# Six-stage transformer pair: the mixing layer's third query-key group made before the loop, its residual rows kept in memory meanwhile

## The chip, the core and the metric

The kernel runs on one core of a Trainium2 chip. The metric is the device time of one execution in microseconds (us). The core has a matrix engine, TensorE (PE in the profile; PEld is its weight load), a vector engine (DVE), a scalar engine (ACT), GpSimd (POOL), and SyncE (SP), which only issues transfers here. The engines run their own instruction streams and meet at semaphores. TensorE writes to PSUM, which has eight banks; everything else lies in SBUF or in the chip's main memory.

## What is computed

The reference runs six stages over 2048 rows (4 sequences of 512) of width 256. The change touches the fourth, the mixing layer, and of it only this part:

```python
xn1 = layernorm(x, ln1_g, ln1_b)
pot = xn1 @ w_pot + b_pot
gamma = softplus(pot[..., 1]) + GAMMA_FLOOR
x = x + bk_core_diag(V, gamma) @ w_bk + b_bk      # V = pot[..., 0]
xn2 = layernorm(x, ln2_g, ln2_b)
q, k, v = split(xn2 @ w_qkv + b_qkv)              # 8 heads of 64
# per step t and head:
W = exp(-gamma_t * DT) * W + ETA * outer(k_t, v_t)
out_t = q_t @ W
x = x + out @ w_out + b_out
xn3 = layernorm(x, ln3_g, ln3_b)
x = x + gelu(xn3 @ w_ff1 + b_ff1) @ w_ff2 + b_ff2
```

`bk_core_diag` is a diagonal of an inverse by continued fractions, forward and backward along each sequence: a long row of small dependent steps.

## The kernel before

All of `mixer_core` is written out by hand, one program for each engine; nothing reorders it. Rows are handled in 16 tiles of 128 (t = 0 to 15) and in four groups of four tiles, 512 rows each (j = 0 to 3). `QK` has room for the queries and keys of two groups; the group with an even j uses the first half, the one with an odd j the second.

The query-key products need the second layer norm, and that needs the continued fractions. The kernel gets around this by linearity. It multiplies the weights with the rows of the first normalisation, which are there early, into "raw" products, and adds later a correction: a product of a small matrix `KT` (72 rows) with per-row terms `C` (72 x 2048). Each raw product is made in split precision: three matrix products (`products`, L158 to L160), of high with high, high with low and low with high parts, for each half of the contraction. So one block of 128 features for one group costs six matmuls of 512 columns, and a group has eight such blocks.

What stands where, before the change:

- **Front.** DVE normalises, PE transposes, ACT copies into `XT` (L2984), and in between makes the high part of the weights (`high_weights`, L2976); DVE makes the low part (`low_qkv`, L3137). `high_rows` (ACT) and `low_rows` (DVE) split `XT` into `hi` and `lo`, group by group in the order of `ROWS`. DVE takes up the potentials (L3150) when a transfer of them has landed.
- **Raw products** of groups 1 and 0: `raw(n)`, n = 0 to 15, on PE; ACT moves each from PSUM to `QK` (`keep_raw`, L3027). DVE at the same time runs the continued fractions; a small transfer through the SP and GpSimd queues (`gather_matrices`, L2543) feeds its scan (L3232 on).
- **The room.** After `raw(15)`, 32 one-column matmuls (L2796) and the products of `values(0)`, PE waits for the chain on DVE: for `am_ready` (two small matmuls, L2849), then for `c_ready` (L2803, `turn_terms`: the terms turned into `C`).
- **Head of the loop.** PE makes `correct(n)` (L2819), one matmul of 512 columns for a feature block of a group; DVE adds it into `QK` with `fix(n)` (L3340). Eight of group 0 and two of group 1 are ahead of `scores(0)`; two more follow in each of t = 1, 2, 3.
- **The loop** over t. PE: `values(t)` (its last matmul is L2858), `project(t-2)` (ends with L2881), `scores(t)` (L2892), `keys(t)` (L2906), `turn(t-3)` (L2941), `read_out(t-1)` (L2922, L2925, L2929). DVE: `values` (L3346), the fixes, `add_out` (L3380), `masked` (L3354), `normalize`, `keep_low`, `update`. `keys(t)` writes the bank that `project(t-2)` used, so it waits until `add_out(t-2)` has read it. GpSimd makes `QS` (L2675).
- **Groups 2 and 3** are made whole inside the loop: `group(2)` ahead of `values(8)` and `group(3)` ahead of `values(12)`, each 8 blocks of six products and one correction (L2831), which ACT copies into `QK` (L3067).

## Time and profile before

| | us |
|---|---|
| median of 3 runs | 1740.44 (1740.4 to 1746.12) |
| the profiled execution | 1742.43 |
| its span (first to last instruction) | 1740.7 |
| the mixing layer in it, from its first load to the start of the feed-forward part | 800.6 to 1052.2 |
| first `raw` product / last one kept | 836.7 / 861.2 |
| first turned terms (`turn_terms(0)`) | 878.3 |
| `scores(0)` | 888.4 |

### The profile page before, as it was taken

Reading aid. Unit: us, or ns where it says so; the run is one execution under the profiler, and the core shown is the slowest. Engines: PE = TensorE matmul, PEld = TensorE weight load, DVE = VectorE, ACT = ScalarE, POOL = GpSimd, SP = SyncE. Lnnn points to the kernel's source line nnn. Section 1 sums busy time; section 2 is a strip of 40 time slices with the busy share of each in tenths; the row PEclk is TensorE's granted clock in tenths of the full one; section 3 lists DMA queues with packets and bytes.
Section 4 is the critical chain, followed back from the end, with each engine's and each line's share of the span. In section 5 each row is a group of like instructions: output and inputs, shape, how many; then the busy total and the mean of one; then the engine's idle time right before and its main releaser. Section 6 shows DMA issues by size and latency. Waiting matters only on the chain. (4 is left out here: it accounts for less than half of the span.)

```text
span 1740.7 us, 29569 instructions
## 1 busy us (share of the span) xinstructions
PE 1466.5 (84%) x10630; PEld 1220.3 (70%) x10630; DVE 1047.7 (60%) x2026; ACT 892.2 (51%) x1585; POOL 947.7 (54%) x763
## 2 busy tenths in 40 slices
PE   5888888899977876994879997985884999999994
PEld 1567567577864665992668887973673888888883
DVE  6768878779967864536776454458747332322224
ACT  4888798799934643653712235535443422222231
POOL 0599699799936843962021135030533639593871
PEclk8889999999988996997979998988895999999997
DMA  3000101011021027523000000030025522242144
GB/s 138 18 34 25 49 26 49 25 50 49 26 74 39 2 82 237 186 76 128 2 1 25 1 2 1 1 90 10 2 87 188 161 56 99 85 144 84 55 152 172
DMA packets 54779, 118.81 MB, mean 68 GB/s; under 512 B 14262, under 2 KB 35132, under 8 KB 47216
## 3 DMA queue, kind: packets, MB, share of 16 engines
q1 hardware_dynamic: 45904, 84.00, 14.2%
q0 software_dynamic: 8576, 32.91, 5.7%
q8 instruction: 91, 1.49, 0.4%
q14 instruction: 48, 0.39, 0.1%
q10 hardware_dynamic: 160, 0.02, 0.0%
HBM read 92.41 MB, written 24.43 MB: 67 GB/s over the span
## 5 line engine op out<-in xcount | busy, mean ns | idle before, releaser
L878 POOL TENSOR_TENSOR HC<-H,CB 128x512 f32<-128x512 f32 x256 | 321.4, 1282 | 75.6 <-DVE H L786 62.6
L604 ACT ACTIVATE UT<-DTXT,BT 128x512 f32<-128x512 f32 x256 | 181.9, 712 | 29.3 <-PE ps L452 28.8
L452 PE MATMUL ps<-ident,UT 128*128 128x128 f32 x1024 | 166.2, 288 | 30.0 <-DVE H L786 15.9
L452 PEld LDWEIGHTS ps<-ident,UT 128*128 128x128 f32 x1024 | 123.4, 147 | 92.7 <-DVE H L786 40.9
L614 ACT ACTIVATE dA<-DT,nA 128x512 f32<-128x512 f32 x256 | 181.8, 712 | 1.8 <-DVE H L786 1.7
L786 DVE TENSOR_TENSOR_SCAN H<-dA,ps 128x512 f32<-128x512 f32 x128 | 151.9, 1211 | 47.7 <-PE ps L452 37.7
L786 DVE TENSOR_TENSOR_SCAN H<-dA,HL,ps 128x512 f32<-128x512 f32 x128 | 157.4, 1267 | 23.3 <-PE ps L452 20.9
L461 PE MATMUL ps<-ident,HC 128*128 128x128 f32 x1024 | 158.2, 283 | 9.0 <-POOL HC L878 7.8
L2323 DVE TENSOR_TENSOR f_XN<-f_XN,ps 128x1024 f32<-128x1024 f32 x39 | 47.6, 1221 | 153.1 <-PE ps L160 153.1
L461 PEld LDWEIGHTS ps<-ident,HC 128*128 128x128 f32 x1024 | 123.8, 146 | 15.0 <-POOL HC L878 14.6
L158 PE MATMUL ps<-f_W,f_DIT 128*128 x312 | 127.5, 408 | 1.8 <-issue 1.8
L160 PE MATMUL ps<-f_W,f_DIT 128*128 x312 | 124.2, 398 | 0.0
L159 PE MATMUL ps<-f_W,f_DIT 128*128 x312 | 123.5, 396 | 0.0
L2029 POOL TENSOR_TENSOR f_W<-f_stage,f_zeros 128x2048 fp32r<-128x2048 f32 x18 | 64.9, 3605 | 83.0 <-POOLq L2019 82.5
L2316 DVE TENSOR_TENSOR f_HT<-ps,f_HT 128x512 fp32r<-128x512 f32 x78 | 50.2, 685 | 97.0 <-ACT f_HT L2190 96.9
L158 PE MATMUL ps<-f_W,f_HT 128*128 x312 | 88.3, 283 | 1.7 <-issue 1.7
L159 PE MATMUL ps<-f_W,f_HT 128*128 x312 | 88.2, 283 | 0.0
L160 PE MATMUL ps<-f_W,f_HT 128*128 x312 | 87.5, 280 | 0.0
L2031 POOL TENSOR_TENSOR f_W<-f_stage,f_W 128x2048 fp32r<-128x2048 f32 x18 | 83.1, 4618 | 1.4
L2675 POOL TENSOR_TENSOR h_QS<-mix_QK,h_EB 128x512 f32<-128x512 f32 x16 | 20.6, 1287 | 109.2 <-PE ps L2925 64.5
L2196 ACT ACTIVATE f_XN<-ps 128x1024 f32<-128x1024 f32 x39 | 40.0, 1027 | 76.3 <-PE ps L160 76.3
L1080 POOL TENSOR_TENSOR a_PN<-a_SC,a_th 128x1232 f32<-128x1232 f32 x16 | 38.4, 2415 | 69.0 <-DVE a_told L1387 62.4
(626 smaller groups left out, 4134.6 us busy)
## 6 DMA issues: line engine op xcount, KB each, us to landing
CB<-m_c_rows SPq DMA_DIRECT2D x16, 1024.0 KB, 4.7
f_w<-in_f_w SPq DMA_DIRECT2D x16, 1024.0 KB, 5.2
f_stage<-in_f_w POOLq DMA_DIRECT2D x15, 1024.0 KB, 5.1
f_stage<-in_f_w SPq DMA_DIRECT2D x9, 1024.0 KB, 7.1
f_xn_rows<-f_XN SPq DMA_DIRECT2D x8, 512.0 KB, 12.3
f_W<-f_y_rows SPq DMA_DIRECT2D x8, 512.0 KB, 7.5
f_rows_in<-f_DI SPq DMA_DIRECT2D x23, 128.0 KB, 2.0
f_DI<-f_rows_in SPq DMA_DIRECT2D x23, 128.0 KB, 2.2
```

The lines of the kernel that those rows point to most:

```text
L158: pe.matmul(out, ah, bh, start=first, stop=False)
L159: pe.matmul(out, ah, bl, start=False, stop=False)
L160: return pe.matmul(out, al, bh, start=False, stop=last)
L452: ins = pe.transpose(PS[4 + G % UR][:, t * P:(t + 1) * P], UT[:, n % 2, t, c * P:(c + 1) * P], g.ident[:, :])
L461: ins = pe.matmul(PS[t][:, c * P:(c + 1) * P], HC[:, G % YR, t * P:(t + 1) * P], g.ident[:, :], start=False, stop=(u == NU - 1), is_transp ...
L604: act.activation(UT[:, N % 2, t, :], DTXT[:, k % 2, t, :], ACT.Copy, scale=BT[:, k % 2, t, n:n + 1]).then_inc(ut_ready, 1)
L614: act.activation(dA[:, G % AR, :], DT[:, k % 2, c, :], ACT.Exp, scale=nA[:, c, n:n + 1]).then_inc(da_ready, 1)
L786: dve.tensor_tensor_scan(H[:, G % HR, :], dA[:, G % AR, :], PS[4 + G % UR][:, :], first, ALU.mult, ALU.add).then_inc(h_ready, 1)
L878: pool.tensor_tensor(HC[:, y, :], H[:, s, :], CB[:, n // 4 % CR, n % 4, :], ALU.mult).then_inc(hc_ready, 1)
L2029: pool.tensor_tensor(hi, stage[:, q, :], zeros[:, 0:1].to_broadcast([P, PART]), ALU.add).then_inc(hi_ready, 1)
L2031: pool.tensor_tensor(lo, stage[:, q, :], hi.bitcast(F32), ALU.subtract).then_inc(lo_ready, 1)
L2316: dve.tensor_tensor(HT[:, 1, (k - 1) % 2, 4 * hf:4 * hf + 4, :], PS[7 if hf else 4][:, :].rearrange("p (c n) -> p c n", c=4), HT[:, 0, (k ...
```

## The change

Group 2's raw products move out of the loop. `raw(n)` for n = 16 to 23 stands in `values(0)`: five blocks ahead of the wait for `am_ready`, three between the two small matmuls and the wait for `c_ready`. ACT keeps them in the room of the residual rows `X`, since both halves of `QK` are taken. So `X` is first stored to main memory (four transfers of 512 KB on the SP queue, after the bias loads and ahead of the matrix gather), and it is loaded back once all fixes are made. `group(2)` is gone; `group(3)` stays.

Corrections are cut by half groups of 256 rows: one `correct(n)` is now two matmuls of 256 columns for two feature blocks, in one bank, and one `fix(n)` adds both. There are 24 instead of 16, placed by `FIXED_AT`: six in t = 0 (four of them ahead of `scores(0)` by its wait), then 3, 4, 3, and two in each of t = 4 to 7. From the seventh on, `correct(n)` waits for `fix(n-2)`. The turning of the fourth group's terms moves to t = 1.

In the front, DVE takes over the high part of the weights (`split_qkv`) and the first two high rows (`high_first`) from ACT; `high_rows(2)` and `low_rows(2)` move from after the raw products, and from t = 4, to before the scan.

```diff
-        TERMS = (3, 5, 6, 7)
+        THIRD = (3, 1, 5, 7)
+        TERMS = (3, 6, 7, 6)
+        FIXED_AT = [(4, 5), (6, 7, 8), (9, 10, 11, 12), (13, 14, 15), (16, 17), (18, 19), (20, 21), (22, 23)] + [()] * (NT - 8)
-        def wait_group(eng, j):
-            if j < 2:
-                eng.wait_ge(qk_fixed, 8 * (j + 1))
+        def wait_group(eng, t):
+            if t < 3 * GT:
+                eng.wait_ge(qk_fixed, 4 * (t // 2 + 1))
...
             # SyncE, after the bias loads
+                s.wait_ge(x_read, 1)
+                for q in range(4):
+                    s.dma_start(x_rows[:, q * 1024:(q + 1) * 1024], g.X[:, 4 * q:4 * q + 4, :].rearrange("p t d -> p (t d)")).then_inc(x_kept, 16)
                 s.wait_ge(ones_ready, 2)
                 s.wait_ge(mm_ready, 1)
                 gather_matrices(s, 0)
...
+                s.wait_ge(qk_fixed, 24)
+                for q in range(4):
+                    s.dma_start(g.X[:, 4 * q:4 * q + 4, :].rearrange("p t d -> p (t d)"), x_rows[:, q * 1024:(q + 1) * 1024]).then_inc(x_back, 16)
...
             # TensorE, correct(n)
+                    pair, i = n // 4, n % 4
+                    cols = slice(pair * 256, (pair + 1) * 256)
+                    if n < 6:
                         bank = FIX[n % 4]
...
+                        bank = 1 - n % 2
+                        pe.wait_ge(qk_fixed, n - 1)
...
+                    if n >= 16:
+                        pe.wait_ge(c_kept, 3)
+                        pe.wait_ge(lo_ready, n // 2 - 7)
+                    for f in (2 * i, 2 * i + 1):
+                        ins = pe.matmul(PS[bank][:, f % 2 * 256:f % 2 * 256 + 256], KT[:, f * P:(f + 1) * P], C[:, cols],
+                                        start=True, stop=True)
+                    ins.then_inc(fix_ready, 1)
...
             # TensorE, values(0)
+                        for n in range(16, 21):
+                            raw(n)
                         pe.wait_ge(am_ready, 1)
...
+                        for n in range(21, 24):
+                            raw(n)
+                        pe.wait_ge(raw_kept, 21)
                         pe.wait_ge(c_ready, 1)
                         turn_terms(0)
...
+                    for n in FIXED_AT[t]:
+                        correct(n)
+                    if t == 1:
+                        pe.wait_ge(c_kept, 2)
+                        turn_terms(3)
...
             # TensorE, the loop
-                    if 2 * GT <= t < NT and t % GT == 0:
-                        group(t // GT)
+                    if t == 3 * GT:
+                        group(3)
...
             # ScalarE
-                    if t in (10, 14):
-                        high_weights((t - 10) // 4)
...
+                for n in range(16, 21):
+                    keep_raw(n)
                 act.wait_ge(v2_ready, 1)
                 act.activation(st2[:, :], v2[:, :], ACT.Sqrt, bias=g.eps[:, 0:1]).then_inc(st2_ready, 1)
+                for n in range(21, 24):
+                    keep_raw(n)
...
             # VectorE, front
+                split_qkv(0)
+                split_qkv(1)
+                dve.wait_ge(xt_ready, NT)
+                high_first(0)
+                low_rows(0)
+                high_first(1)
                 dve.wait_ge(ch_loaded, 64)
```

On TensorE, from the two small matmuls to `scores(0)` and `keys(0)`. Before:

```order
1668 L2849 MATMUL ps<-r_fold,r_am 128x16 x2
1669 L2803 MATMUL ps<-ident,h_CT 72x128 x4
1670 L2858 MATMUL ps<-mix_KT,h_C 128x512
1671 L2819 MATMUL ps<-h_C,mix_KT 128x512 x4
1672 L2803 MATMUL ps<-ident,h_CT 72x128 x12
1673 L2819 MATMUL ps<-h_C,mix_KT 128x512 x6
1674 L2892 MATMUL ps<-mix_QK 128x128 x8
1675 L2906 MATMUL ps<-ident,mix_QK 128x128 x4
```

After (18 raw products stand between the first two rows shown, and 30 ahead of the first):

```order
1698 L2876 MATMUL ps<-r_fold,r_am 128x16 x2
...
1717 L2821 MATMUL ps<-ident,h_CT 72x128 x4
1718 L2888 MATMUL ps<-mix_KT,h_C 128x512
1719 L2843 MATMUL ps<-h_C,mix_KT 128x256 x8
1720 L2821 MATMUL ps<-ident,h_CT 72x128 x8
1721 L2843 MATMUL ps<-h_C,mix_KT 128x256 x4
1722 L2924 MATMUL ps<-mix_QK 128x128 x8
1723 L2938 MATMUL ps<-ident,mix_QK 128x128 x4
```

The ten corrections of 512 columns became six pairs of 256 columns, and four of the twelve later turns moved out of t = 0.

On DVE, from the masks of `DM` to t = 2 (`h_XN<-ps` is the copy of the values, `mix_QK` a fix, `h_XN<-ps,h_DM` is `masked`). Before:

```order
595 L3172 TENSOR_TENSOR h_DM<-h_DM,upper 128x512 x4
596 L3346 COPY h_XN<-ps 128x512
597 L3340 TENSOR_TENSOR mix_QK<-mix_QK,ps 128x512 x10
598 L3354 TENSOR_TENSOR h_XN<-ps,h_DM 128x1024
599 L3346 COPY h_XN<-ps 128x512
600 L3340 TENSOR_TENSOR mix_QK<-mix_QK,ps 128x512 x2
601 L3354 TENSOR_TENSOR h_XN<-ps,h_DM 128x1024
602 L3361 TENSOR_TENSOR h_HB<-ps,h_HB 128x512
603 L3372 SCALAR_TENSOR_TENSOR h_WS<-h_WS,h_dec,ps 64x4x64 x2
604 L3346 COPY h_XN<-ps 128x512
605 L3340 TENSOR_TENSOR mix_QK<-mix_QK,ps 128x512 x2
606 L3380 SCALAR_TENSOR_TENSOR Hrow<-ps,h_alpha,Hrow 128x256
```

After:

```order
601 L3219 TENSOR_TENSOR h_DM<-h_DM,upper 128x512 x4
602 L3398 COPY h_XN<-ps 128x512
603 L3392 TENSOR_TENSOR mix_QK<-mix_QK,ps 128x2x256 x6
604 L3406 TENSOR_TENSOR h_XN<-ps,h_DM 128x1024
605 L3398 COPY h_XN<-ps 128x512
606 L3392 TENSOR_TENSOR mix_QK<-mix_QK,ps 128x2x256 x3
607 L3406 TENSOR_TENSOR h_XN<-ps,h_DM 128x1024
608 L3413 TENSOR_TENSOR h_HB<-ps,h_HB 128x512
609 L3424 SCALAR_TENSOR_TENSOR h_WS<-h_WS,h_dec,ps 64x4x64 x2
610 L3398 COPY h_XN<-ps 128x512
611 L3392 TENSOR_TENSOR mix_QK<-mix_QK,ps 128x2x256 x4
612 L3432 SCALAR_TENSOR_TENSOR Hrow<-ps,h_alpha,Hrow 128x256
```

Ahead of the first `masked` stand six fixes where ten stood; t = 1 and t = 2 have three and four where they had two.

On the SP queue, the transfers of this stage from the last bias load to the second half of the feed-forward weights. Before:

```order
82 L2580 DMA h_KF<-in_h_b_out 1x256
83 L2543 DMA r_Q<-r_MR 1x32x16 x2
84 L2550 DMA r_VJ<-r_W 32x1x4 x2
85 L2587 DMA r_B<-r_AA 64x64
86 L2589 DMA h_EB<-in_h_w_ff 128x1024
87 L2591 DMA h_DM<-in_h_w_ff 128x1024
```

After:

```order
82 L2589 DMA h_KF<-in_h_b_out 1x256
83 L2592 DMA h_x_rows<-X 128x1024 x4
84 L2546 DMA r_Q<-r_MR 1x32x16 x2
85 L2553 DMA r_VJ<-r_W 32x1x4 x2
86 L2599 DMA r_B<-r_AA 64x64
87 L2601 DMA h_EB<-in_h_w_ff 128x1024
88 L2603 DMA h_DM<-in_h_w_ff 128x1024
89 L2606 DMA X<-h_x_rows 128x1024 x4
```

The store of `X` came in ahead of the gather of the scan's matrices, and its load stands last.

## Rows read from the trace of the kernel before

**Rows 1.** Windows: stretch, its length, busy PE, PEld, DVE, ACT, POOL, clock, DMA.

```profile
867.00:873.30 6.30, 0.00 (x0) 0.00 (x0) 3.92 (x21) 0.00 (x0) 0.00 (x0) 0.77 0.01 3
873.30:878.30 5.00, 1.03 (x4) 0.93 (x4) 3.42 (x18) 0.31 (x1) 0.00 (x0) 0.50 0.00 2
878.30:891.00 12.70, 10.41 (x46) 7.58 (x47) 10.83 (x18) 2.29 (x4) 6.56 (x8) 0.63 0.01 1
920.00:948.00 28.00, 28.00 (x271) 24.77 (x268) 20.46 (x42) 6.45 (x16) 3.86 (x3) 1.00 0.09 28
```

**Rows 2.** Timeline, PE in the loop: start, length, instruction, size, count.

```profile
941.97 0.40 PE L2858 MATMUL ps<-mix_KT,h_C 72*128 72x512 f32 x1
...
963.05 0.40 PE L2858 MATMUL ps<-mix_KT,h_C 72*128 72x512 f32 x1
971.09 0.40 PE L2858 MATMUL ps<-mix_KT,h_C 72*128 72x512 f32 x1
```

**Rows 3.** Timeline, PE from the last raw product to the first turn.

```profile
860.44 3.67 PE L2796 MATMUL ps<-mix_b,mix_w 128*128 128x1 f32 x32
...
865.83 0.63 PE L159 MATMUL ps<-mix_l_qkv,mix_lo 128*128 128x512 f32 x1
866.26 0.63 PE L160 MATMUL ps<-mix_h_qkv,XTr 128*128 128x512 f32 x1
...
873.34 1.03 PE L2849 MATMUL ps<-r_fold,r_am 64*128 64x16 f32 x4 [6.46 <-DVE r_am L3298]
878.32 1.07 PE L2803 MATMUL ps<-ident,h_CT 128*72 128x128 f32 x4 [3.95 <-DVEq L3328]
```

**Rows 4.** Timeline, DVE and PE at the head of the loop.

```profile
881.83 0.68 DVE L3346 COPY h_XN<-ps 128x512 f32<-128x512 f32 x1
882.43 2.46 DVE L3340 TENSOR_TENSOR mix_QK<-mix_QK,ps 128x512 f32<-128x512 f32 x4
...
888.43 2.08 PE L2892 MATMUL ps<-mix_QK 64*128 64x128 f32 x16
...
893.92 0.63 PE L2858 MATMUL ps<-mix_KT,h_C 72*128 72x512 f32 x1
...
896.71 1.09 PE L2922 MATMUL ps<-h_XN 128*64 128x128 f32 x16
```

**Rows 5.** Timeline, PE, DVE and POOL in t = 2 and t = 4.

```profile
899.07 1.28 POOL L2675 TENSOR_TENSOR h_QS<-mix_QK,h_EB 128x512 f32<-128x512 f32 x1 [6.87 <-PE ps L2925]
...
901.02 0.39 PE L2858 MATMUL ps<-mix_KT,h_C 72*128 72x512 f32 x1
901.51 0.69 DVE L3346 COPY h_XN<-ps 128x512 f32<-128x512 f32 x1 [0.36 <-DVE h_WS L3372]
...
902.23 1.28 DVE L3340 TENSOR_TENSOR mix_QK<-mix_QK,ps 128x512 f32<-128x512 f32 x2
...
919.03 1.22 DVE L3143 TENSOR_TENSOR XTr<-XT,mix_lo 128x1024 fp32r<-128x1024 f32 x1
...
920.17 0.48 DVE L3380 SCALAR_TENSOR_TENSOR Hrow<-ps,h_alpha,Hrow 128x256 f32<-128x256 f32 x1
...
920.79 0.63 PE L2906 MATMUL ps<-ident,mix_QK 128*128 128x128 f32 x4
```

**Rows 6.** Timeline, the front and the gather: DVE and SP's queue.

```profile
819.37 3.53 DVE L3137 SCALAR_TENSOR_TENSOR mix_l_qkv<-mix_QK,mix_g,mix_h_qkv 128x1536 fp32r<-128x1536 f32 x2
...
827.73 0.18 DVE L3150 COPY r_sp<-r_CH 128x32 f32<-128x32 f32 x1 [4.83 <-DMA r_CH<-h_POT]
...
835.01 0.25 SPq L2580 DMA_DIRECT2D h_KF<-in_h_b_out  x1
...
842.12 1.23 SPq L2543 DMA_DIRECT2D r_Q<-r_MR  x2
...
844.95 0.42 DVE L3232 COPY r_Q<-r_Q 2x512 f32<-2x512 f32 x1 [0.21 <-DMA r_Q<-r_MR]
```

**Rows 7.** The page's DMA issues: count, KB each, median us to landing.

```profile
X<-in_x SPq DMA_DIRECT2D x4, 512.0 KB, 5.2
```

More of the change, by code:

```diff
@@ L2859, in values @@
                     if t == 0:
+                        pe.wait_ge(raw_kept, 22)
                         for n in range(4):
                             correct(n)
-                        for j in range(1, 4):
-                            turn_terms(j)
-                        for n in range(4, 8):
-                            correct(n)
-                    if t < GT:
-                        correct(8 + 2 * t)
-                        correct(9 + 2 * t)
+                        pe.wait_ge(raw_kept, 24)
+                        turn_terms(1)
+                        turn_terms(2)
+                    for n in FIXED_AT[t]:
[3 more added lines that the diff above has]
+                        turn_terms(3)
                 def project(t):
@@ L3053, in _ @@
                     keep_raw(n)
-                high_rows(2)
                 high_rows(3)
@@ L3153, in _ @@
                 dve.sem_inc(sp_in, 1)
-                low_rows(0)
+                low_rows(1)
                 dve.wait_ge(sp_out, 1)
@@ L3337, in fix @@
                     dve.wait_ge(fix_ready, n + 1)
[L3338 to L3340 removed]
+                    bank = FIX[n % 4] if n < 6 else 1 - n % 2
+                    pair, i = n // 4, n % 4
+                    cols = slice(pair % 2 * 256, pair % 2 * 256 + 256)
+                    f = QK[:, pair // 2 % 2, 2 * i:2 * i + 2, cols]
+                    if n >= 16:
+                        dve.wait_ge(qs_ready, GT)
+                        dve.wait_ge(kt_ready, GT)
+                    dve.tensor_tensor(f, XQ[:, 2 * i:2 * i + 2, cols] if n >= 16 else f, PS[bank][:, :].rearrange("p (f n) -> p f n", f=2), ALU.add).then_inc(qk_fixed, 1)
                 def values(t):
@@ L3405, in _ @@
                     if t == 0:
-                        for n in range(8):
+                        for n in range(4):
                             fix(n)
-                    if t < GT:
-                        fix(8 + 2 * t)
-                        fix(9 + 2 * t)
-                    if GT <= t < GT + 2:
-                        low_rows(t - 2)
+                    if t < NT:
+                        for n in FIXED_AT[t]:
+                            fix(n)
+                    if t == GT:
+                        low_rows(3)
                     if 2 <= t < NT + 2:
```

79 lines of the change are left out of this document (43 added, 36 removed).

## The prediction

> **What bounds the kernel now.** Four views, in this order. The windows by stage come first [rows 1]: they show where TensorE is full and where it is not. From 920 to 948 us, in the middle of the mixing loop, it is busy for 28.00 of 28.00 us at full clock while DVE is busy for 20.46 and ACT for 6.45, so whatever TensorE does there is paid in full. Ahead of the loop it stands: 0 of 6.30 us and 1.03 of 5.00 us. Next the timeline of TensorE in the loop [rows 2]. The last matmul of `values` (L2858) comes every 8.04 us (963.05 to 971.09), but 21.08 us apart around `group(2)` (941.97 to 963.05): that group costs 13.04 us for its 56 matmuls, 0.233 us each, and no stall is in it. Then the room [rows 3]: the products of `values(0)` end near 866.7, DVE's chain lets the two small matmuls go at 873.34 and the first turn at 878.32, with 3.95 us of idle between. Last, the head of the loop [rows 4], where DVE sets the pace: its copy of the values starts at 881.83, four fixes take 2.46 us (0.615 each), and `scores(0)` at 888.43 waits for the eighth.
>
> So the path is: DVE's chain to 878.3, DVE's fixes to 888.4, then TensorE without a gap to the end of the layer.
>
> **The group taken out of the loop.** 13.04 us leave t = 8 [rows 2]. Of these the 8 corrections, 8 x 0.233 = 1.9 us, come back as pairs of half width in t = 4 to 7, where TensorE is just as full. I price two matmuls of 256 columns as one of 512, since columns are the same; a fixed part for each could add at most one more 0.233 for each pair, which over 24 pairs would be 5.6 us. The low end is zero, as the matmuls of one transposing group [rows 5] of 128 columns already come 0.16 us or less apart, so their fixed part is small; I take zero. Net: -11.1 us.
>
> **The room.** Five raw blocks, 30 matmuls, now stand ahead of the small matmuls. At 0.233 each they end at 866.7 + 7.0 = 873.7, at the low clock (0.43 apart, 865.83 to 866.26 [rows 3]) at 879.6; the chain is ready at 873.34. The clock is low for `values(0)`, after 3.67 us of one-column matmuls [rows 3]; in the 6.30 us that follow it averages 0.77 [rows 1], so it came back to 2.4 GHz for about half of them although nothing ran. With work there I expect a low start and full speed for the rest: end near 874, under 1 us late. The three blocks behind, 18 x 0.233 = 4.2 us, meet a gap of 3.95: 0.3 late. ACT's eight more copies fall where it is idle (busy 0.31 us in 5.00 [rows 1]). I take +0.3 us in all; the far ends are 0 and, with all 48 at the low clock, +6.3 and then +3.8, 10 us.
>
> **The front.** ACT loses two high parts of the weights and one of the rows, so the transfer of potentials that DVE waited for until 827.73 (4.83 us [rows 6]) starts earlier. DVE instead makes the two high parts: one low part is 3.53 / 2 = 1.77 us [rows 6], a high part between half of that and the whole. It also makes two casts (between half and the whole of the 1.22 us of L3143 [rows 5]) and one `low_rows` (1.22) ahead of that pick-up. That is 4.2 to 7.2 us into an idle of 4.83, from a start that is up to a microsecond earlier. The pick-up lands between 1.5 us earlier and 1.5 us later, and ACT, free by then, answers up to 0.5 us sooner. I take 0.5 us earlier.
>
> **The store of X.** SP issues it behind its last bias load (835.01 [rows 6]): four issues of about 0.6 us each (1.23 us for two in the gather's row [rows 6]), so the last goes at 837.7. The same rows in the other direction landed 5.2 us after issue [rows 7]: near 842.9. The gather of the scan's matrices now stands behind it on the same queue; it was issued at 842.12, and DVE waited for its landing only 0.21 us (844.95 [rows 6]). So a late store goes straight into the chain. A price of 0 to 2.5 us; I take 0.5, since the store should be all but done. GpSimd's half of the gather shares the engines and not the queue. The Trainium skill ("DMA: Bandwidth & Descriptors", section on queues, rings and completion order) says that on each DMA engine descriptors are consumed in ring order; by it the gather could not pass the store, which is the upper half of my range, and no row here shows a small transfer behind a large one in this direction. The load back stands last on SP and is needed only by the feed-forward part over 80 us later: nothing.
>
> **The head of the loop.** `scores(0)` waits for four fixes, not eight: 882.43 + 2.46 = 884.9, so it starts at 885.0, 3.4 us earlier [rows 4]. TensorE's own work ahead of it fits. At the old pace of 5.5 us (888.43 to 893.92, low clock) L2858 of t = 1 stands at 890.5. Now `correct(8)` waits for `fix(6)`: copy 0.49 us after L2858, fix 0.72 after that, 0.64 long (901.02, 901.51, 902.23 [rows 5]) gives 892.4. Behind it stands `turn_terms(3)` (1.07 [rows 3] at the low clock), and behind that GpSimd's clearing of `WS` (some 0.5) and its first `QS` (1.28 [rows 5]), for which `read_out(0)` waits: 895.0 against 896.71 [rows 4]. Net: -1.7 us. What is queued behind that waiting correction is all of t = 1.
>
> **t = 2 to 4.** In t = 2 the third correction waits for `fix(9)`, ready 0.49 + 0.72 + 0.64 = 1.85 us after L2858, and the fourth for `fix(10)`, 2.5; `project` starts at 2.8 where it started at 0.23 + 2 x 0.233 = 0.70: +2.1 us. In t = 3 only the third waits: 2.2 against 0.70, +1.5 us. In t = 4 two fixes (1.28) stand ahead of `low_rows`, so `add_out` starts at 921.45 and not 920.17, and `keys`, which waits for it, at 922.1 and not 920.79 + 0.47 [rows 5]: +0.8 us. In t = 5 to 7 the two fixes take the place that `low_rows` had in t = 4 and 5: no wait. Other DVE work has 7.5 us of slack in 28 [rows 1].
>
> **Sum.** -11.1 + 0.3 - 0.5 + 0.5 - 1.7 + 2.1 + 1.5 + 0.8 = -8.1 us. On the profiled execution, span 1740.7 and 1.7 around it, 1742.4 becomes 1734.3; that execution is 2.0 us above the median of the three runs. On the median: 1740.4 - 8.1 = **1732.3 us**.
>
> **Rivals.**
> 1. *The clock is at 2.4 GHz at the head of the loop* (the raw products keep TensorE active until just before), or the front gives its whole 2 us. `scores(0)` to L2858 would take 3.0 instead of 5.5 us. For it: the engine is no longer idle for 10 of 12 us. Against: from 878.3 to 891 it was busy 10.41 of 12.70 us and yet averaged 0.63 [rows 1]. 1729.5 us (1728 to 1730.5).
> 2. *The raw products run at the low clock, or the gather lands late.* Half of the ends above, 3 to 7 us: 1737 us.
> 3. *It does not do what it says:* the time taken out of t = 8 is partly given back, as something else (a weight load, GpSimd's low parts) ends the layer, or the half-width pairs cost more than their columns. For it: 16 more matmuls than before; against: no idle on TensorE in the loop. Some 4 us lost: 1736.5 us.
> 4. *Slower: the new waits bring the clock down in the loop.* TensorE stands for 1 to 2 us in each of t = 1, 2 and 3. An iteration of 8.04 us costs about 16 at 1.2 GHz, so two whole iterations at the low clock cost 16 us: 1748.3. It decides from 17 us on (8.1 + 8.7), that is two iterations and more. For it: the low clock at the head with an engine that is over 80% busy [rows 1]. Against: the waits are a fifth of an iteration, and the matmuls around them are dense. The Trainium skill ("TensorE: Matmul & The Clock Gate", the section on a second failure mode) reports that frequent short idles between matmul groups make the clock swing; by that rule this rival would hold, and no row of the loop shows such idles yet.
>
> **How the numbers follow.** A measurement of this kernel tells about 0.5%, 8.7 us, from no change: faster is below 1731.7, slower above 1749.1. The forecast case (1730 to 1735) has 0.50, rival 1 0.20, rival 2 0.15, rival 3 0.08, rival 4 0.07. A third of the forecast case lies below 1731.7, so faster has 0.17 + 0.20 = 0.37; of rival 4 most is slower, 0.06; the rest, 0.57, is within 0.5%. The range leaves out the best edge of rival 1, the worst of rivals 2 and 3, and rival 4: 1728 to 1739.
>
> **What would show it.** Around t = 8 L2858's successors should be 8.04 us apart. The raw blocks should end near 874 us (span time, as before) with the clock back at 1.00 within 3 us of their start; `scores(0)` should start near 885 and wait for a fix. DVE's wait for the gather should be below 1 us. In t = 2 and 3 TensorE should wait 1 to 2 us for DVE at the corrections. The forecast is wrong if that gather wait is several us, if the clock reads 0.50 in the room or in t = 1 to 3, or if iterations of t = 4 to 7 grow by more than 0.5 us (0.8 more in t = 4).

## The result, and the profile after

| | kernel before | the change |
|---|---|---|
| median (7 runs of each) | 1741.91 us | 1729.84 us |
| lowest and highest | 1740.4 to 1746.12 | 1727.05 to 1734.94 |
| ratio, 95% interval | 1 | 0.9939 (0.9923 to 0.9955) |
| the profiled execution, its span | 1742.43, 1740.7 | 1727.05, 1725.3 |

The change is 10.6 us faster by the ratio (7.8 to 13.4), where 8.1 were forecast; 1732.3 was said for the time and the range was 1728 to 1739. A second set of runs of the same two kernels gave 0.9946 (0.9929 to 0.9963), 9.4 us.

The two profiled spans differ by 15.4 us, and not all of that is the change's. The mixing layer's first instruction on DVE stands at 800.64 us before and at 796.88 after: 3.8 us were gained in stages that the change does not touch. So all places below are counted from that first instruction ("in the layer"), and both kernels were profiled twice. The windows of the room, the head and the loop after the change (stretch, its length, busy PE, PEld, DVE, ACT, POOL, clock, DMA) answer to [rows 1]:

```profile
858.00:861.00 3.00, 3.00 (x8) 2.32 (x8) 2.69 (x13) 2.09 (x2) 0.00 (x0) 0.50 0.00 0
861.00:864.00 3.00, 3.00 (x13) 2.40 (x12) 1.21 (x8) 0.60 (x1) 0.00 (x0) 0.83 0.03 8
864.00:867.00 3.00, 3.00 (x15) 2.41 (x14) 1.76 (x9) 1.24 (x3) 0.00 (x0) 1.00 0.00 0
867.00:873.00 6.00, 6.00 (x28) 4.66 (x27) 3.76 (x20) 2.54 (x5) 0.00 (x0) 1.00 0.00 0
873.00:879.00 6.00, 4.00 (x27) 2.96 (x25) 6.00 (x11) 2.15 (x4) 2.73 (x4) 1.00 0.01 3
879.00:886.00 7.00, 6.53 (x31) 5.63 (x31) 3.22 (x5) 0.69 (x1) 0.00 (x0) 0.51 0.00 0
910.00:940.00 30.00, 29.28 (x274) 26.15 (x272) 23.19 (x45) 6.96 (x16) 4.75 (x4) 1.00 0.01 2
```

The room is full now: TensorE is busy for 6.00 of 6.00 us where it stood for 6.30. The clock is at 0.50 under `values(0)` and the first raw products (858 to 861 us), is back at 1.00 for the rest, and is lost once more at the head (0.51 from 879 to 886).

The timeline of PE in the room and at the head (start, length, instruction, size, count, idle before and what ended it) answers to [rows 3] and [rows 4]:

```profile
861.29 0.63 PE L160 MATMUL ps<-mix_lo,mix_l_qkv 128*128 128x512 f32 x1
861.72 0.53 PE L158 MATMUL ps<-mix_lo,mix_h_qkv 128*128 128x512 f32 x1
862.09 0.40 PE L159 MATMUL ps<-XTr,mix_h_qkv 128*128 128x512 f32 x1
...
868.25 0.61 PE L2876 MATMUL ps<-r_fold,r_am 64*128 64x16 f32 x4
...
873.09 0.60 PE L2821 MATMUL ps<-ident,h_CT 128*72 128x128 f32 x4
...
879.47 2.08 PE L2924 MATMUL ps<-mix_QK 64*128 64x128 f32 x16 [0.69 <-DVE mix_QK L3392]
...
884.95 0.63 PE L2888 MATMUL ps<-mix_KT,h_C 72*128 72x512 f32 x1
885.38 0.87 PE L2843 MATMUL ps<-h_C,mix_KT 72*128 72x256 f32 x4
886.96 0.50 PE L2843 MATMUL ps<-h_C,mix_KT 72*128 72x256 f32 x2 [0.71 <-DVE mix_QK L3392]
...
889.93 1.09 PE L2955 MATMUL ps<-h_XN 128*64 128x128 f32 x16 [0.36 <-issue]
```

The small matmuls (L2876) wait for nobody now: DVE had their input ready at 867.2, and they are 1.1 us late behind the raw blocks (0.8 in the second profile). `scores(0)` (L2924) waits for the fourth fix, as the forecast said.

And the loop, answering to [rows 2] and [rows 5]. L2888 is the last matmul of `values(t)`, here for t = 2, 3, 4, 5, 6 and then 8 and 9; L2843 is a correction, L2938 is `keys(4)`:

```profile
894.24 0.40 PE L2888 MATMUL ps<-mix_KT,h_C 72*128 72x512 f32 x1
...
896.19 1.10 PE L2843 MATMUL ps<-h_C,mix_KT 72*128 72x256 f32 x4 [1.08 <-DVE mix_QK L3392]
...
904.70 0.39 PE L2888 MATMUL ps<-mix_KT,h_C 72*128 72x512 f32 x1
...
906.65 0.50 PE L2843 MATMUL ps<-h_C,mix_KT 72*128 72x256 f32 x2 [1.09 <-DVE mix_QK L3392]
...
914.80 0.39 PE L2888 MATMUL ps<-mix_KT,h_C 72*128 72x512 f32 x1
...
918.97 0.63 PE L2938 MATMUL ps<-ident,mix_QK 128*128 128x128 f32 x4 [0.72 <-DVE Hrow L3432]
...
924.05 0.39 PE L2888 MATMUL ps<-mix_KT,h_C 72*128 72x512 f32 x1
...
932.56 0.39 PE L2888 MATMUL ps<-mix_KT,h_C 72*128 72x512 f32 x1
...
949.57 0.40 PE L2888 MATMUL ps<-mix_KT,h_C 72*128 72x512 f32 x1
...
957.61 0.40 PE L2888 MATMUL ps<-mix_KT,h_C 72*128 72x512 f32 x1
```

The hole of 21.08 us around t = 8 is gone. Two iterations have grown to 10.46 and 10.10 us by their added corrections and the waits for DVE in them, one to 9.25, and those of t = 5 to 7 to 8.5 by their four half matmuls.

### The profile page after: what moved, and what is told of

Its sections match the earlier page's. It is cut to its first block and busy times, and to the rows that moved or that the text cites. A ratio compares the mean times of both kernels' runs of the same rounds, so it can differ in the third digit from the quotient of the medians.

```text
span 1725.3 us, 29649 instructions
## 1 busy us (share of the span) xinstructions
PE 1461.4 (85%) x10654; PEld 1220.1 (71%) x10654; DVE 1054.5 (61%) x2038; ACT 886.3 (51%) x1581; POOL 947.9 (55%) x763
## 3 DMA queue, kind: packets, MB, share of 16 engines
q8 instruction: 92, 1.51, 0.4%
## 5 line engine op out<-in xcount | busy, mean ns | idle before, releaser
L786 DVE TENSOR_TENSOR_SCAN H<-dA,HL,ps 128x512 f32<-128x512 f32 x128 | 157.3, 1267 | 23.7 <-PE ps L452 20.6
L2691 POOL TENSOR_TENSOR h_QS<-mix_QK,h_EB 128x512 f32<-128x512 f32 x16 | 20.6, 1288 | 92.8 <-PE ps L2958 71.6
```

Source lines behind the costliest of these rows:

```text
L786: dve.tensor_tensor_scan(H[:, G % HR, :], dA[:, G % AR, :], PS[4 + G % UR][:, :], first, ALU.mult, ALU.add).then_inc(h_ready, 1)
```

## Where the time went: one table for all executions

Each row is one profiled execution. The first column is the absolute place of the layer's first DVE instruction; the others are counted from it: DVE's pick-up of the potentials, `turn_terms(0)`, `read_out(0)`, the last `values` matmul of t = 2, and ScalarE's first `g_GF`, the start of the feed-forward part.

| | layer starts | pick-up | first turn | read_out(0) | t = 2 | g_GF |
|---|---|---|---|---|---|---|
| before | 800.64 | 27.09 | 77.68 | 96.07 | 100.38 | 253.22 |
| before_again | 801.77 | 30.31 | 80.85 | 98.23 | 102.54 | 255.38 |
| the change | 796.88 | 24.66 | 76.21 | 93.05 | 97.36 | 243.57 |
| after_again | 802.18 | 25.46 | 76.96 | 92.63 | 96.94 | 243.11 |
| front_only | 797.09 | 25.31 | 76.03 | 93.41 | 97.72 | 250.55 |
| fetch_moved | 801.31 | 26.15 | 76.03 | 94.52 | 98.84 | 251.68 |
| halves_only | 798.61 | 27.18 | 77.75 | 92.79 | 97.10 | 253.72 |
| store_twice | 800.09 | 25.43 | 79.73 | 95.39 | 99.69 | 245.91 |
| packed | 800.92 | 25.42 | 76.97 | 92.64 | 96.95 | 244.39 |
| even_pace | 801.38 | 25.91 | 76.59 | 89.29 | 93.59 | 236.92 |
| even_late_low | 801.84 | 25.34 | 76.88 | 91.15 | 95.46 | 238.07 |
| ub_behind | 802.76 | 25.77 | 76.99 | 90.42 | 94.73 | 238.18 |
| best | 799.94 | 25.16 | 75.92 | 89.27 | 93.57 | 236.24 |

The mean of the two executions of before and of the change: g_GF at 254.30 and 243.34, so 11.0 us in the layer. By stretch: pick-up -3.6, from there to the first turn +1.0, to `read_out(0)` -1.6, to t = 2 nothing, from there to `g_GF` -6.7 (152.84 and 152.85 us before, 146.21 and 146.17 after). What follows the layer is alike: from `g_GF` to the end of the span 686.8 and 685.3 us before, 684.9 and 685.3 after. The 15.4 us between the two first spans are 3.8 ahead of the layer, 9.65 in it and 2.0 behind it.

## The experiments

All ratios are to the kernel before, timed in turn with it on the same chip.

**The change and the kernel before once more.** No edit.

> The change once more, unaltered, to see what differs between two executions of one kernel. Theory A (the head's clock and the time ahead of the layer differ by chance from execution to execution): the start of the layer lies somewhere between 796 and 802 us, the clock at the head falls to 0.50 at another place or not at all, and the last values matmul of t = 0 and that of t = 2 stand between 15.6 (full clock) and 19.7 us apart (first profile of the change: 19.7); waits that are made of durations repeat within 0.1 us: 10.46 and 10.10 us for t = 2 and t = 3, 9.25 for t = 4. Theory B (both belong to the kernel): the layer starts at 796.9 again within 0.5 us, and t = 0 to t = 2 takes 19.7 us within 0.5.

> The kernel before once more, one look. Theory A (chance): the layer's start is anywhere between 796 and 802 us, and the stretch from the turned terms to read_out(0), 18.4 us in the first profile, comes out up to 3 us shorter or longer, with another course of the clock. Theory B (it belongs to the kernel): 800.6 and 18.4 us again, within 0.5.

The change: 1733.11 us median of 7 runs, ratio 0.9946 (0.9929 to 0.9963). Theory A held in both, but for a start of the layer at 802.18, a little beyond its 802. The layer started 5.3 us later than in the first profile; t = 0 to t = 2 took 18.56 us, not 19.73; the waits of the loop came back to 0.02 us: 10.48, 10.09, 9.25. In the kernel before, the stretch from the turned terms to `read_out(0)` took 17.38, not 18.39 us, and the pick-up stood 3.2 us later. That last one is a lesson on the front: ScalarE waits there for the potentials' matmuls, 1.51 and 2.03 us in the first profile and 3.11 and 3.12 in the second, and DVE waits behind it. Why these waits are longer in the second is not shown.

**The front alone.**

```diff
 kernel before, and of the change only:
+                split_qkv(0)
+                split_qkv(1)
+                high_first(0)
+                low_rows(0)
+                high_first(1)
                 dve.wait_ge(ch_loaded, 64)
...
-                low_rows(1)
+                low_rows(2)
```

The last two lines stand ahead of the scan; `high_rows(2)` stands early on ScalarE, as in the change.

> The kernel before with the new front alone: the high parts of the weights and of two groups of rows on DVE, high_rows(2) and low_rows(2) ahead of the scan. No store, no third group in the room, corrections as before. Theory A (what the first trace of the change shows: the pick-up of the potentials 2.4 us earlier, counted from the layer's first load, and no wait left there): the small matmuls and turn_terms(0) stand 2.0 to 2.4 us earlier than in the kernel before, counted the same way, scores(0) as much, and the loop is unchanged: -2.2 us, ratio about 0.9987. Theory B (the forecast: the front is worth 0.5 us, and the chain's gain has another source): turn_terms(0) 0 to 0.8 us earlier, ratio 0.9995 to 1.

1736.25 us, ratio 0.9968 (0.9952 to 0.9985), 5.6 us (2.6 to 8.4). In the layer the pick-up came 1.8 us earlier than in the first profile of before and 5.0 earlier than in the second, the first turn 1.65 and 4.8, `g_GF` 2.7 and 4.8. Theory A for the sign and the place, though neither pair gives its 2.0 to 2.4; the size depends on which execution of before it is held against, and the timed runs, which take many, say more than its 2.2. Theory B fell. Why the pick-up moves is in the timelines of the changed kernel, ScalarE's first and then DVE's:

```profile
812.56 0.68 ACT L3004 ACTIVATE h_POT<-ps,h_b_pot 5x512 f32<-5x512 f32 x1 [1.50 <-PE ps L2738]
...
815.80 0.68 ACT L3004 ACTIVATE h_POT<-ps,h_b_pot 5x512 f32<-5x512 f32 x1 [2.03 <-PE ps L2738]
```

```profile
813.09 0.26 DVE L3169 TENSOR_REDUCE r_mk<-ident 64x4 f32<-64x64 f32 x1 [2.58 <-PE ps L2747]
...
813.39 1.00 DVE L3173 TENSOR_SCALAR mix_h_qkv<-mix_QK,mix_g 128x1536 fp32r<-128x1536 f32 x1
814.43 1.82 DVE L3174 SCALAR_TENSOR_TENSOR mix_l_qkv<-mix_QK,mix_g,mix_h_qkv 128x1536 fp32r<-128x1536 f32 x1
...
818.95 0.69 DVE L3185 CAST mix_lo<-XT 128x1024 fp32r<-128x1024 f32 x1
...
821.54 0.18 DVE L3197 COPY r_sp<-r_CH 128x32 f32<-128x32 f32 x1
...
823.99 0.19 DVE L3203 TENSOR_SCALAR r_sp<-r_sp 128x48 f32<-128x48 f32 x1 [0.82 <-ACT r_sp L3033]
```

The pick-up (L3197) has no wait in brackets; in [rows 6] it had 4.83 us. DVE's own work fills the whole stretch from 813.09 to 821.54. The last part of the transfer landed at 820.29, so a landing later by up to 1.2 us would not be seen. ScalarE and SyncE issue that transfer 19.6 us after the layer's start, where it was 23.3. DVE also starts its work at 16.2 us in the layer where it started at 18.4 (17.0 and 20.6 in the second profiles): its wait was for the last transposes, these for ScalarE's copies, and among those copies stood the two high parts of the weights, 1.56 us each, that ScalarE has lost.

**Corrections by half groups alone.**

```diff
 kernel before, group(2) stays:
+        FIXED_AT = [(4, 5), (6, 7, 8), (9, 10, 11, 12), (13, 14, 15)] + [()] * (NT - 4)
...
+                    for f in (2 * i, 2 * i + 1):
+                        ins = pe.matmul(PS[bank][:, f % 2 * 256:f % 2 * 256 + 256], KT[:, f * P:(f + 1) * P], C[:, cols],
```

> The kernel before with corrections by half groups alone, for groups 0 and 1, in the change's pace (6, 3, 4, 3 in t = 0 to 3) and with turn_terms(3) in t = 1; group(2) stays in the loop, the front is the old one. Theory A (the head gains 1.5 us because scores(0) waits for four fixes, t = 2 and t = 3 lose 2.2 and 1.6 us, as TensorE waits for the third and fourth fix of an iteration): the last values matmul of t = 2 to t = 3 stands 10.4 us apart, t = 3 to t = 4 10.1 us, and the whole is 2.3 us slower, ratio about 1.0013. Theory B (the waits in t = 2 and 3 come from the third group's work around them, not from the halves): both distances stay below 8.8 us, and the whole is 1.5 us faster, ratio 0.9991.

1741.68 us, ratio 0.9993 (0.9982 to 1.0003). No difference, between the two theories in time. In the trace theory A holds in the loop, to the hundredth: t = 2 and t = 3 take 10.46 and 10.10 us, and from t = 2 to `g_GF` it is 156.6 us, 3.8 more than before. But the head gave 2.3 to 3.4 us (15.04 from the first turn to `read_out(0)`, against 17.38 and 18.39), more than the 1.5 of theory A. In the timeline of PE in this kernel the waits stand with no third group near:

```profile
895.71 0.39 PE L2864 MATMUL ps<-mix_KT,h_C 72*128 72x512 f32 x1
895.94 0.63 PE L2824 MATMUL ps<-h_C,mix_KT 72*128 72x256 f32 x4
897.66 1.10 PE L2824 MATMUL ps<-h_C,mix_KT 72*128 72x256 f32 x4 [1.09 <-DVE mix_QK L3354]
```

So the halves pay for themselves and no more. Their worth is that the third group's corrections can follow in t = 4 to 7.

**Two corrections in each iteration.**

```diff
-        FIXED_AT = [(4, 5), (6, 7, 8), (9, 10, 11, 12), (13, 14, 15), (16, 17), (18, 19), (20, 21), (22, 23)] + [()] * (NT - 8)
+        FIXED_AT = [(2 * t + 4, 2 * t + 5) for t in range(10)] + [()] * (NT - 10)
...
-                        pe.wait_ge(lo_ready, n // 2 - 7)
+                    if n >= 12:
+                        pe.wait_ge(lo_ready, n // 2 - 5)
...
-                    pe.wait_ge(qk_fixed, min(16 + 2 * t, 24))
+                    pe.wait_ge(qk_fixed, min(12 + 2 * t, 24))
```

The two waits follow from the table: they guard the two banks that the corrections share with `turn(t)`.

> The change with one table altered: after the six corrections of t = 0 there are two in each of t = 1 to 9, instead of 3, 4, 3 and then two in t = 4 to 7; the same 24 corrections and the same work. Theory A (only the third and fourth correction of an iteration make TensorE wait): the waits in t = 1, 2 and 3 go, the last values matmuls of t = 2, 3, 4 stand 8.5 us apart, t = 8 and 9 grow by 0.47 us each, and the whole is 3.5 to 4.5 us faster than the change, ratio to the kernel before about 0.9915 where the change has 0.9939. Theory B (two corrections wait just as well, now in more iterations): t = 6 to 9 grow by 1 us or more each, and the gain is below 1 us.

1728.59 us, ratio 0.992 (0.9904 to 0.9937), as forecast; from the change's two ratios it cannot be told apart by time alone. The trace tells: t = 2 and t = 3 take 8.28 and 8.51 us, t = 8 and t = 9 take 8.50 and 8.51, and from t = 2 to `g_GF` it is 143.3 us where the change has 146.2. The rest of its 6.4 us in the layer is the head, where two things differ. The iterations t = 0 and t = 1 took 7.94 and 7.65 us here; in the change they took 10.44 and 9.29, then 9.50 and 9.07. In t = 1 the wait at the third correction is gone. In t = 0 it is the clock, which in this execution read 1.00 throughout: even_late_low below has the same table and the low clock there, and takes 9.49 and 7.67. So the table is worth 2.9 us from t = 2 on and 1.4 in t = 1, and the other 2 us are the clock's, and chance. Theory A; of theory B nothing is seen, t = 5 to 9 take 8.50 or 8.51 us each. The wait of `keys(4)` is still there.

**And low_rows(3) out of t = 4.**

```diff
-                    if t == GT:
+                    if t == 10:
                         low_rows(3)
```

> The change with two corrections in each of t = 1 to 9, and with low_rows(3) on DVE moved from t = 4 to t = 10, where no fix stands beside it. Theory A (in t = 4 add_out is late because two fixes and low_rows(3) stand ahead of it, 2.5 us of DVE work, while 1.2 us of it alone fit): the distance from t = 4 to t = 5 falls from 9.25 to 8.5 us, t = 10 to t = 11 stays at 8.04, and the whole is 0.75 us faster than even_pace; ratio to the kernel before about 0.9915. Theory B (low_rows makes the same wait wherever it stands): 8.8 us for t = 10 to t = 11, no gain.

1727.64 us, ratio 0.9905 (0.9874 to 0.9936). It was timed together with after_again: its four times (1723.22 to 1727.73) lie below all seven of the change (1729.19 to 1735.19). t = 4 takes 8.51 us where it took 9.25, and t = 10 takes 8.06: theory A, 0.7 us from t = 2 on.

**The store of X doubled.**

```diff
-                for q in range(4):
-                    s.dma_start(x_rows[:, q * 1024:(q + 1) * 1024], ...).then_inc(x_kept, 16)
+                for r in range(2):
+                    for q in range(4):
+                        s.dma_start(x_twice[:, r, q * 1024:(q + 1) * 1024], ...).then_inc(x_kept, 16)
```

> The change with its store of X doubled: eight issues of 512 KB instead of four on SyncE's queue, into two places, ahead of the gather of the scan's matrices; ScalarE's keep_raw(16) waits for all eight. Theory A (what stands ahead on the queue must land first, and the single store costs nothing only because it lands some microsecond before the gather's issue): the store's last landing moves to about 842 us, DVE waits 4 to 6 us for the gather where it waited 0.2, and turn_terms(0) and the whole come 3.5 to 5.5 us later than in the change, ratio to the kernel before about 0.9965. Theory B (small transfers pass large ones, as they share the engines): DVE's wait grows by less than 1.5 us and the whole by less than 1 us.

1734.96 us, ratio 0.9949 (0.9925 to 0.9972), which by time alone is not to be told from the change. SP's queue of the changed kernel, then SP's queue of store_twice, then its DVE:

```profile
828.51 2.88 SPq L2592 DMA_DIRECT2D h_x_rows<-X  x4
835.31 1.22 SPq L2546 DMA_DIRECT2D r_Q<-r_MR  x2
```

```profile
832.47 7.87 SPq L2594 DMA_DIRECT2D h_x_rows<-X  x8
840.45 2.51 SPq L2547 DMA_DIRECT2D r_Q<-r_MR  x2
```

```profile
845.61 0.42 DVE L3281 COPY r_Q<-r_Q 2x512 f32<-2x512 f32 x1 [3.70 <-DMA r_Q<-r_MR]
```

DVE waits 3.70 us where the change waits 0.21, and the first turn is 2.8 to 3.5 us later in the layer; `g_GF` 2.3 to 2.8. That is the sign and nearly the size of theory A. Its reason, the order on one queue, is not shown, for DVE waits for two halves of the gather. SyncE's half is late in ways that theory A did not name: SyncE itself is busy with eight issues until 840.3, a microsecond beyond the moment at which DVE's matrices were ready (its next memset started at 839.35); each issue takes 1 us instead of 0.7; the gather's own two issues take 2.51 instead of 1.22. But GpSimd issues the other half on a queue of its own, at 839.86, as soon behind that memset as in the change (0.5 us). The DMA issues of this half, from issue to landing (the last figure), in the change and in store_twice:

```profile
r_Q<-r_MR POOLq DMA_DIRECT2D x2, 2.0 KB, 1.7
```

```profile
r_Q<-r_MR POOLq DMA_DIRECT2D x2, 2.0 KB, 4.6
```

It landed at 845.16, 0.45 us before DVE went on, so some 3.2 of the 3.70 us would have been waited for it alone, and no order on SyncE's queue and no slow issue there explains them. What it shares with the store is the DMA engines: its packets (queue q0) move only from 843.5 on, when the store's are nearly done. The single store has been issued by 831.4, four microseconds ahead of the gather. The prediction drew on the rule of the Trainium skill ("DMA: Bandwidth & Descriptors", section on queues, rings and completion order) that descriptors are consumed in ring order. This trace does not speak against it, but a half on another queue was held up as long, so it does not show that rule to be the reason either.

**The one-column matmuls behind the raw blocks.** In ub_behind all eight blocks stand ahead of the small matmuls and the 32 one-column matmuls (L2814 of the change) between these and the first turn. In best four of the 32 (`bias(0)` below) stand ahead of the small ones, and ScalarE's two scalings of the weights are in t = 5 and t = 7, not both in t = 9 as in ub_behind.

```diff
 best, against even_late_low, in values(0):
-                        for n in range(16, 21):
+                        for n in range(16, 24):
                             raw(n)
...
+                        bias(0)
                         pe.wait_ge(am_ready, 1)
...
-                        for n in range(21, 24):
-                            raw(n)
+                        for f in range(1, FC):
+                            ins = bias(f)
```

> As even_late_low, and in the room the order is turned: all eight raw blocks of the third group first, then the two small matmuls, then the one-column matmuls (L2814 of the change, here behind the small ones), then the turned terms; ScalarE's scaling of the feed-forward weights moves to t = 9. Theory A (the one-column matmuls take the clock down for what follows, which costs values(0) and the first raw blocks 3 us, and these make the small matmuls a microsecond late): the clock stays at 1.00 until the raw blocks end, 12.6 us after values(0) starts, the small matmuls wait for DVE alone and stand 13.5 us after the scan's last copy (14.5 in the change), and turn_terms(0) comes 1.0 us earlier; the clock is now at 0.50 at the head, which costs up to 2.5 us there: between 1 us faster and 1.5 us slower than even_late_low. Theory B (TensorE is held down in this place whatever it does, since it has been dense for 30 us): the raw blocks still run 0.43 us apart for some microseconds with no one-column matmul ahead, and the small matmuls gain nothing.

> As ub_behind, mended in two places: the first four of the 32 one-column matmuls stand ahead of the two small matmuls, in the 0.6 us in which TensorE waited for DVE, and ScalarE's two scalings are in t = 5 and t = 7 and not both in t = 9. Theory A (in ub_behind turn_terms(0) was 0.6 us late because the 32 one-column matmuls took 4.9 us while DVE's chain to the terms takes 4.84 with its wait, and t = 10 to t = 11 lost 0.88 us to two scalings in a row): turn_terms(0) 4.9 us after the small matmuls where ub_behind has 5.46, t = 10 to t = 11 back at 8.04, all together 1.4 us faster than ub_behind, ratio to the kernel before about 0.989. Theory B (turn_terms(0) was late because the clock had fallen and its wait for the copies of the raw blocks came last): no gain in the room, 0.9 us in all.

ub_behind: 1725.89 us, ratio 0.9897 (0.9865 to 0.993). best: 1727.31 us, ratio 0.9912 (0.9891 to 0.9933). Two windows of best:

```profile
857.00:870.00 13.00, 12.55 (x54) 10.16 (x55) 8.62 (x37) 5.55 (x9) 0.99 (x2) 1.00 0.02 3
873.00:882.00 9.00, 8.22 (x38) 7.42 (x38) 8.26 (x22) 1.59 (x4) 1.99 (x4) 0.50 0.01 2
```

With no one-column matmul ahead of them the raw blocks run at 1.00 from the first to the last (13 us), where the change has 0.50 in that place; the clock is lost behind the one-column ones instead, for 9 us. So theory A on the clock, theory B fell: what came before a stretch counted, not the place. It is no fixed rule, though. In twelve executions the clock fell 2.1 to 3.5 us after the first one-column matmul; in fetch_moved, with all 32 in the old place, it read 1.00 under them and for 5 us behind them, and fell at 869.3, while TensorE waited in the room. The small matmuls came 13.56 us after the scan's last copy and 13.46 in best (14.53 and 14.46 in the change), but the first turn stood 5.46 us behind them, since the 32 one-column matmuls (5.05 us) now stand between; in best 5.09, against 4.84. Net 0.35 us and 0.8. In even_pace, with the old order, the clock happened to fall later (3.5 us after the first one-column matmul, 2.2 in the change) and to come back sooner, and the same stretch was 0.9 us shorter too, 13.65 us; so this gain is no larger than the difference between two executions. The mend of t = 10 is clear: 8.92 us in ub_behind, 8.06 in best. best has the earliest `g_GF` of all, 236.24, 7.1 us ahead of the change's mean, but only 0.7 ahead of even_pace. By time even_late_low, ub_behind and best are 15 to 18 us ahead of the kernel before and cannot be told from each other, so best's two mends show in its trace alone. The first two were timed together with the change and are faster than it; best was not, and the intervals of the two ratios overlap.

**Corrections crowded into t = 2.**

```diff
+        FIXED_AT = [(4, 5), (6, 7, 8), (9, 10, 11, 12, 13, 14, 15), (), (16, 17), (18, 19), (20, 21), (22, 23)] + [()] * (NT - 8)
```

> The change with the corrections crowded: 6, 3, 7 and none in t = 0 to 3, then two in t = 4 to 7 as before; so TensorE waits in t = 2 for five fixes in a row, 0.64 us apart. Theory A (the waits cost what they last, and the clock holds): t = 2 to t = 3 takes 10.46 + 3 x 0.64 = 12.4 us, t = 3 to t = 4 8.0 us where the change has 10.1, the granted clock reads 1.00 in both, and the two together are within 0.3 us of the change's 20.6. Theory B (the slower rival of the forecast: a few microseconds of matmuls with gaps bring the clock to 0.50): t = 3 to t = 4 takes 12 us or more.

A single time, 1732.55 us, beside 1742.84 of the kernel before. The windows of t = 2 (in three parts) and of t = 3:

```profile
897.87:901.60 3.73, 2.37 (x12) 1.50 (x10) 3.34 (x6) 0.00 (x0) 0.95 (x1) 1.00 0.00 0
901.60:905.60 4.00, 3.90 (x18) 3.55 (x17) 2.10 (x4) 0.00 (x0) 0.00 (x0) 0.57 0.00 0
905.60:911.59 5.99, 5.99 (x59) 5.26 (x59) 4.22 (x9) 1.47 (x3) 1.29 (x1) 1.00 0.00 0
911.59:919.63 8.04, 8.04 (x75) 7.13 (x74) 5.42 (x12) 1.74 (x4) 1.29 (x1) 1.00 0.01 2
```

Neither theory whole. t = 2 took 13.72 us, not 12.4: after a stretch in which TensorE was busy for 2.37 of 3.73 us the clock did fall, to 0.57 for the next 4 us, and cost 1.3. But it came back within the iteration, and t = 3 took 8.04, so theory B's price of a whole iteration is not paid in this one execution. The two together are 21.8 us against 20.6 in the change. The Trainium skill ("TensorE: Matmul & The Clock Gate", the section on a second failure mode) reports of another kernel that short idles between groups of matmuls make the clock swing. This trace agrees; but in the change, with one wait of 1.1 us an iteration, the clock read 1.00 in every window of t = 2 and 3, in both profiles.

**Whose instruction load delays r_B.** A wait that nobody had forecast: `r_B<-r_AA`, one small transfer in DVE's chain, took 1.7 us from issue to landing with the old front (before, before_again, halves_only) and 2.5 to 2.8 with the new one (nine executions of eight kernels). The DMA queues of front_only in the half microsecond of that transfer, and in the next:

```profile
q1 hardware_dynamic: 75, 0.02, 15.1%
q14 instruction: 1, 0.01, 6.2%
```

```profile
q1 hardware_dynamic: 5, 0.00, 1.0%
```

One packet of instruction loading moves beside it, and five of the transfer's 80 packets, a sixteenth, come later. In before all 80 move together and q14 is silent. The last packet starts 0.34 us later than in before, the landing is 0.86 later; what makes the other half of that is not in these rows.

```diff
 front_only, ahead of DVE's wait for the last transposes:
+                for n in range(24):
+                    ch.add(dve.memset(mv3[:, n % NT, :], 0.0))
...
```

> front_only with 24 tiny memsets of an unused tile on DVE, in the 3.2 us in which it waits for TensorE's last transposes ahead of mk2. Theory B (the collision is chance, or the instruction load is another engine's, or the landing is longer for another reason): the wait stays at 2.6 to 2.8 us.

The memsets took 0.61 us of an idle time, and the same place reads, DVE and then the DMA queues:

```profile
870.15 0.22 DVE L3296 TENSOR_TENSOR r_s<-r_AA,r_B 64x64 f32<-64x64 f32 x1 [1.83 <-DMA r_B<-r_AA]
```

```profile
q1 hardware_dynamic: 80, 0.02, 16.1%
```

The wait is 1.83 us again, the small matmuls come 12.70 us after the scan's last copy (13.54 in front_only): theory A, with its numbers. The q14 packet that started 1.2 us behind the transfer's issue in front_only starts 4.1 us ahead of it here. A single time, 1742.12 us, 1740.41 for the kernel before beside it, says nothing on 0.9 us. The Trainium skill ("DMA: Bandwidth & Descriptors", section on queues, rings and completion order) says that each DMA engine takes turns between its queues a packet at a time; five packets, one engine's share of 80, are what that would hold up, and front_only's rows agree. store_twice's do not show such turns: there GpSimd's small packets, on a queue of their own, moved only when the store's were nearly done.

## Why the prediction was right, and where not

The time, 1729.84 us, fell into the range, but just below the forecast case's 1730 to 1735 and into rival 1's 1728 to 1730.5. Rival 1 had two conditions joined by "or": the clock at 2.4 GHz at the head, or a front that gives its whole 2 us. The first did not happen in the change, the second did, and more. The mechanism of the loop is as forecast; that the whole came out only 2.5 us off the 8.1 has some luck in it, since a front worth 4 us and not 0.5 was met by 0.9 us more of losses in the room and at `r_B`. By its terms, against the layer's stretches:

- **Group 2 out of the loop (-11.1), t = 2 (+2.1), t = 3 (+1.5), t = 4 (+0.8).** Together -6.7; measured -6.63 and -6.68 in the two pairs of profiles. One by one: t = 2 grew from 8.29 to 10.46 us, t = 3 from 8.51 to 10.10, t = 4 from 8.06 to 9.25, of which 0.47 is the corrections'. Pricing two matmuls of 256 columns as one of 512 was right: four of them lengthened t = 5, 6 and 7 by 0.45 to 0.48 us each, where columns alone say 0.47.
- **The head (-1.7).** Measured -1.55 and -1.7, -1.6 between the means. But the term rests on a clock that is not the same twice. From t = 0 to t = 2 two executions of one kernel differ by 1.0 us (before) and 1.2 (the change), and even_pace and even_late_low, which are alike there, by 1.6. The head at 2.4 GHz was seen in even_pace; in the change the clock fell there both times.
- **The room (+0.3).** The right mechanism, too small a size. The raw blocks did start at the low clock and were at 1.00 after 1.3 us, well within the 3 us said. But `values(0)` and the later part of the one-column matmuls ran at 0.50 too, so that these took 4.85 us instead of 3.67 [rows 3], and the small matmuls came 1.0 us late (0.8 to 1.1).
- **The store (+0.5).** Zero: DVE's wait for the gather is 0.21 us, as in [rows 6]. The bound of 2.5 was earned, since double the store makes DVE wait 3.5 us longer, if not by the queue's order alone. Its issues ended 3.9 us ahead of the gather's (4.4 said) and its last part landed 0.6 us after that issue (0.8 said); the gather needs 2.8 us from its first issue to its last landing with the store ahead of it, and as much without it (front_only): so small an overlap is not felt.
- **The front (-0.5).** The step that failed. The forecast priced DVE's new work rightly (4.2 to 7.2 us; it is 2 x 1.00 for the high parts, 2 x 0.69 for the casts, 1.22 for the low rows, 4.6) and ScalarE's sooner answer (0.6 us, 0.5 said). It let DVE start "up to a microsecond earlier"; it started 2.2 earlier in the first pair and 3.6 in the second, since the work taken from ScalarE had stood among the copies that TensorE's last transposes wait for. The pick-up came 2.4 us earlier, and 3.6 between the means, since in one execution the old front waited 3 us longer. In ten executions of the new front the pick-up lies between 24.7 and 26.2, in three of the old one between 27.1 and 30.3.
- **Not in the sum:** `r_B`, a landing 0.9 us later, 0.75 us of it in the chain.

So -8.1 became -11.0 in the layer (-0.5 for the front became -3.6 at the pick-up and -0.6 behind it; room, store and `r_B` are +1.7 together, where +0.8 was said, and small matmuls at the full clock take off 0.1). By time the front alone is 5.6 of the 10.6 us (2.6 to 8.4). Rivals 2 and 3 did not occur. Rival 4 has a true mechanism, but its price was too high: packed shows the clock low for less than 4 us and not for two iterations. The forecast for the halves (t = 2 and 3 pay what the head gives) was kept by halves_only; what it did not ask was whether that pace is needed. It is not: two an iteration meet every deadline, and some 4.3 us of the change's waits (2.9 from t = 2 on, 1.4 in t = 1) come from its own table.

## What to carry to other kernels

Work that is spread over iterations should be given out no faster than its own deadlines ask, and no faster than the engine behind it can take it up without a wait: the same 24 corrections cost some 4.3 us more in one table than in another. When work is taken from an engine, follow who waits for what stands behind it on that engine, through the next engine too; that, not the cover over the new work, was the larger part of the front's gain. And count places from the stage's own start, in at least two executions, before a difference of two spans is explained: here 3.8 of 15.4 us lay ahead of the stage and 2.0 behind it, and up to 3 at a wait that varies.

## What was not expected of the hardware

- Instruction loading meets data. One 8 KB load packet on queue q14 beside a transfer of 16 KB in 80 packets made it land 0.8 to 1.1 us later, in nine executions of nine, and 24 tiny instructions ahead moved it away.
- One-column matmuls count as busy in the rows (4.85 us for 32) and yet the clock fell to 0.50 within 2.1 to 3.5 us of their start in twelve of thirteen executions: in best it is at 1.00 for 13 us of products and at 0.50 for the 9 us from 2.9 us after the first of them (870.14) on. In fetch_moved they left it at 1.00.
- A small transfer of GpSimd's, on its own queue, took 4.6 us instead of 1.7 beside a store of eight times 512 KB from SyncE's queue.
- SyncE's issues took longer with more of them in a row: 0.72 us each for four stores of 512 KB, 0.98 each for eight, and the two small ones behind them 2.51 us instead of 1.22.
- DVE made a scaled copy of 128 x 1536 elements in 1.00 us, where ScalarE took 1.56; the cast of 128 x 1024 took 0.69.
